# Value products of the full attention layers in two halves of the query columns, and transposed scores in the order of heads 0 to 3

**Profile.** How to read it: one execution, slowest core, us unless ns; L and a number is a source line. 1 busy time by engine, 2 the same in 40 slices (tenths; PEclk the granted TensorE clock), 3 DMA queues, 4 the chain that set the end, 5 groups by cost and what they waited for, 6 DMA issues and landing times. The chain is left out here.

```text
span 3051.4 us, 43992 instructions
## 1 busy us (share of the span) xinstructions
PE 2722.9 (89%) x16108; PEld 1061.9 (35%) x16156; DVE 2292.8 (75%) x2994; ACT 1830.6 (60%) x3729; POOL 530.3 (17%) x847
## 2 busy tenths in 40 slices
PE   5989898999999998789968999999987889968778
PEld 2447443122222222533322222222225533326336
DVE  5466555999999995577758999999973767755893
ACT  2212323588888886446645888888874746646203
POOL 0000001101100110122312111011001322322671
PEclk9997999799999998889987999999998989989889
DMA  3210122300000000221113000000000221110000
GB/s 114 84 61 2 53 87 60 113 19 20 20 20 20 20 11 24 76 62 48 39 33 135 20 20 19 17 17 19 20 18 21 69 65 42 39 32 28 0 0 15
DMA packets 72256, 120.79 MB, mean 40 GB/s; under 512 B 16993, under 2 KB 44129, under 8 KB 68874
## 3 DMA queue, kind: packets, MB, share of 16 engines
q1 hardware_dynamic: 72042, 117.98, 12.0%
HBM read 94.45 MB, written 23.48 MB: 39 GB/s over the span
## 5 line engine op out<-in xcount | busy, mean ns | idle before, releaser
L1306 DVE TENSOR_REDUCE arena<-ps 128x1 f32<-128x1024 f32 (+7 forms) x1536 | 1567.6, 1064 | 215.7 <-PE ps L934 137.7
L1184 ACT ACTIVATE arena<-ps 128x512 f32<-128x512 f32 (+3 forms) x2816 | 1382.6, 572 | 389.9 <-PE ps L996 339.2
L928 PE MATMUL ps<-arena 61*128 61x512 bf16 (+4 forms) x2816 | 940.8, 382 | 40.2 <-DVE arena L1306 14.8
L996 PE MATMUL ps<-arena 64*128 64x512 bf16 (+4 forms) x2768 | 738.2, 373 | 69.8 <-ACT arena L1184 41.3
L954 PE MATMUL ps<-arena 128*32 128x512 f32 (+3 forms) x5632 | 716.7, 581 | 0.6 <-POOL arena L1265 0.3
L996 PEld LDWEIGHTS ps<-arena 64*128 64x128 bf16 (+1 forms) x2816 | 206.9, 95 | 788.4 <-ACT arena L1184 553.4
L928 PEld LDWEIGHTS ps<-arena 61*128 61x128 bf16 (+1 forms) x2816 | 260.9, 96 | 343.1 <-DVE arena L1306 283.2
L347 PE MATMUL ps<-xnT,moe_up 128*128 128x512 f32 x448 | 215.5, 606 | 0.0
L1234 POOL TENSOR_TENSOR arena<-arena,ones 16x128 bf16<-16x128 f32 x96 | 42.7, 445 | 952.0 <-ACT arena L1169 901.7
L463 ACT ACTIVATE arena<-ps 128x512 f32<-128x512 f32 x112 | 66.6, 597 | 206.9 <-PE ps L347 206.9
L533 DVE TENSOR_TENSOR arena<-arena,ps 128x512 f32<-128x512 f32 x112 | 76.6, 686 | 147.3 <-ACT arena L463 120.6
(11 more groups left out here) (227 smaller groups left out, 2504.9 us busy)
## 6 DMA issues: line engine op xcount, KB each, us to landing
arena<-m_w SPq DMA_DIRECT2D x40, 256.0 KB, 3.1
arena<-f_q SPq DMA_DIRECT2D x60, 144.0 KB
arena<-f_k SPq DMA_DIRECT2D x180, 48.0 KB
arena<-in_w SPq DMA_DIRECT2D x4, 2048.0 KB
arena<-a_q SPq DMA_DIRECT2D x14, 576.0 KB
arena<-a_k SPq DMA_DIRECT2D x42, 192.0 KB
a_q<-arena SPq DMA_DIRECT2D x44, 96.0 KB, 2.0
a_k<-arena SPq DMA_DIRECT2D x44, 96.0 KB, 2.0
```

Of the source, the lines that this page charges most:

```text
L928: last = nc.tensor.matmul(at[:, k0 // CHUNK, 0:n], score_rows(Qop[par], j, slice(q0, q0 + P)), score_rows(Kop[par], j, slice(k0, k0 + n)), ...
L996: nc.tensor.matmul(ps[:, ring_bank(item), off:CHUNK], shifted_rows(Kop[par], j, slice(kb * P, (kb + 1) * P)), shifted_rows(Qop[par], j, sl ...
L1184: nc.scalar.activation(pr[:, (at % 2) * 4 + j, off:CHUNK], ps[:, ring_bank(item), off:CHUNK], ACT.Exp).then_inc(s.ex, 1)
L1306: nc.vector.tensor_reduce(mq[:, half, j * 4 + qb:j * 4 + qb + 1], src, AXX, ALU.max).then_inc(s.sread, 1)
```

**Timings so far.**

- median of 3 runs: 3053.76 us (3047.24 to 3057.17)
- profiled execution, its own time: 3053.12 us
- its span: 3051.4 us
- PE busy: 2722.9 us (89%)
- DVE busy: 2292.8 us (75%)
- ACT busy: 1830.6 us (60%)
- L954, value products: 716.7 us, 5632 instructions
- L996, transposed scores: 738.2 us, 2768 instructions
- L928, scores: 940.8 us, 2816 instructions
- L1306, row maxima: 1567.6 us, 1536 instructions

**Reference program.**

```python
def _L1_ffn_ref(x, ln_g, ln_b, wq, wk, wv, wo, gate_w, w1, b1, w2, b2):
    H = 32
    ...
    q = (xn @ wq).reshape(B, S, H, hd)
    k = (xn @ wk).reshape(B, S, H, hd)
    v = (xn @ wv).reshape(B, S, H, hd)
    att = jnp.einsum('bqhd,bkhd->bhqk', q, k) / np.float32(np.sqrt(hd))
    p = jax.nn.softmax(att, axis=-1)
    o = jnp.einsum('bhqk,bkhd->bqhd', p, v).reshape(B, S, D) @ wo + x
    ...
```

**Patch.** The four value products of a step, 512 query columns wide, become eight of 256 columns in the full layers: the first four are issued after the second transposed score tile and its score piece, the other four at the step's end. Those of the first key block of a half, which start the accumulation, stay whole at the step's end. In the full layers the transposed scores go in the order of heads 0, 1, 2, 3 instead of 0, 2, 1, 3, for TensorE and for ScalarE; the score order stays 2, 0, 3, 1. The causal layers are unchanged.

```diff
-            ST_ORDER = [0, 2, 1, 3] if SIDES == 2 else [0, 1, 2, 3]
+            ST_ORDER = [0, 1, 2, 3]
...
-                def attend(u, vpar, at):
+                def attend(u, vpar, at, half=None):
                     qc, kb, off = steps[at]
-                    pe.wait_ge(s.ex, u * 4 * NS + 4 * at + 4 + 3)
+                    if half == 0 and kb == 0:
+                        return
+                    cols = slice(off, CHUNK) if half is None or kb == 0 else \
+                        slice(half * (CHUNK // 2), (half + 1) * (CHUNK // 2))
+                    if half != 1 or kb == 0:
+                        pe.wait_ge(s.ex, u * 4 * NS + 4 * at + 4 + 3)
...
                     for j in range(GROUP):
-                        last = nc.tensor.matmul(ps[32 * j:32 * j + 32, O_BANK, off:CHUNK],
+                        last = nc.tensor.matmul(ps[32 * j:32 * j + 32, O_BANK, cols],
                                                 vx[vpar][:, kb, j, :],
-                                                pr[:, (at % 2) * 4 + j, off:CHUNK],
+                                                pr[:, (at % 2) * 4 + j, cols],
                                                 start=kb == 0, stop=at in ends,
                                                 tile_position=(0, 32 * j), skip_group_check=True)
-                    last.then_inc(s.av, 1)
+                    if half != 0:
+                        last.then_inc(s.av, 1)
...
+                        def values_behind(half):
+                            if at:
+                                attend(u, par, at - 1, half)
+                            elif u:
+                                attend(u - 1, (par + 2) % 3, NS - 1, half)
+
                         for i, j in enumerate(ST_ORDER):
...
                             if (SIDES == 2 or i % 2) and todo:
                                 run(todo.pop(0))
+                            if full and i == 1:
+                                values_behind(0)
                         while todo:
                             run(todo.pop(0))
-                        if at:
-                            attend(u, par, at - 1)
-                        elif u:
-                            attend(u - 1, (par + 2) % 3, NS - 1)
+                        values_behind(1 if full else None)
```

**Estimate beforehand.** The prediction took VectorE's row maxima in the full layers, 96% busy, as the bound, with only its gaps winnable: 52 us at most, three quarters of it counted, 39 us, giving 3015 us, range 2997 to 3046.

**Effect.** The kernel now needs 1.5% less time.

After the change the kernel takes 2999.78 us, the median of four runs (2989.95 to 3024.68); before it took 3050.5 us beside them. The ratio is 0.9849, 95% interval [0.9822, 0.9876]. The profiled execution took 2989.95 us, its span is 2988.2 us; the profile after thus shows the quickest of the four.

The account below looks back on a forecast made before the run.

Parts of the forecast that it names:

- The bound that was named: Full attention layers: VectorE's row maxima set the pace, 96% busy; only gaps of 0.82 us per half unit can be won.
- The wait of 0.55 us for VectorE: Just before the value block at a step's end: the second score tile waits 0.55 us, so the block runs late.
- The sum: Two full layers, 16 units of two halves: 64 x 0.82 = 52 us at most, three quarters counted, 39 us.
- the term of the layers: Gain in the two full attention layers from shorter VectorE gaps: 39 us counted, of 52 us at most.
- The head order: Full layers: the new order puts transposed score and score in opposite row halves throughout; no size of its own given.
- The second start of the value products: Four more products per step, restarting the FP32 block: 0.1 to 0.2 us of TensorE, which shorter waits should cover.
- That the block has to be cut: Value block of 1.06 us at a step's end, cut into two of about 0.53: scores trail freed banks half as much.

**Why the forecast of 3015 us was right, and by which reasons it was not.**

**The main cause.** In the full layers a step held two chains of nearly the same length, and the whole block of value products, 1.00 us, stood in both; the change takes 0.42 us of it out of each (0.57 in place of 0.99 us from the block's start to the next transposed score), and halves of units went from 19.89 to 18.77 us. The first chain runs through ScalarE: the first transposed score, its exponential, the fourth transposed score that needs the first one's bank (the ring has three), the block behind it, the next step's first transposed score. The second runs through VectorE: a score waits until VectorE has read the one two places before, the block stands behind the score's second piece, and the next scores behind the block. One step in the timeline of the kernel before (L996 transposed scores, L928 scores, L1184 exponentials, L954 value products):

```profile
1102.18 0.39 PE L996 MATMUL ps<-arena 64*128 64x512 bf16 x1
...
1102.60 2.06 ACT L1184 ACTIVATE arena<-ps 128x512 f32<-128x512 f32 x4 [0.33 <-PE ps L996]
...
1103.25 0.09 PEld L996 LDWEIGHTS ps<-arena 64*128 64x128 bf16 x1
...
1103.29 0.38 PE L928 MATMUL ps<-arena 61*128 61x512 bf16 x1
...
1103.60 1.06 PE L954 MATMUL ps<-arena 128*32 128x512 f32 x8
1104.59 0.09 PEld L996 LDWEIGHTS ps<-arena 64*128 64x128 bf16 x1 [0.84 <-ACT arena L1184]
```

The exponential that begins at 1102.60 lasts 0.60 us, the fourth transposed score's weights load 0.05 us behind its end, and the block of 1 us runs only then: 2.41 us from 1102.18 to 1104.59. VectorE released the second score at 1103.06 after 0.55 us of waiting, its second piece follows at 1103.29, and the block begins 0.31 us behind that. So the two chains end within 0.04 us of each other. The changed kernel does half of the block earlier, while TensorE would wait. One of its half steps, and the one place in a half of a unit where a score still waits for VectorE:

```profile
1082.37 0.64 PE L959 MATMUL ps<-arena 128*32 128x256 f32 x8
...
1082.94 0.39 PE L1008 MATMUL ps<-arena 64*128 64x512 bf16 x1
1082.94 0.39 PE L928 MATMUL ps<-arena 61*128 61x512 bf16 x1
...
1083.16 0.38 PE L1008 MATMUL ps<-arena 64*128 64x512 bf16 x1
1083.17 0.38 PE L928 MATMUL ps<-arena 61*128 61x512 bf16 x1
...
1083.47 0.64 PE L959 MATMUL ps<-arena 128*32 128x256 f32 x8
...
1088.40 0.09 PEld L928 LDWEIGHTS ps<-arena 61*128 61x128 bf16 x1 [0.49 <-DVE arena L1317]
```

Half a block and two pairs side by side, 1.10 us from block to block, 2.21 us a step, and no wait between them. The chain through the bank is now 0.42 + 0.60 + 0.05 + 0.32 + 0.57 = 1.96 us. A longer one, in which the first half of the block waits for the exponentials of the step before, comes to an estimated 0.42 + 1.1 + 0.04 + 0.57 = 2.13 us, with the links that were measured with the whole block moved to the middle of the step. What bounds a regular step is now VectorE: the starts of its reductions lie 1.131 us apart, 2.26 us for the two of a step. TensorE gains 0.05 us a step on it and gives that back in the first step of a half, in the wait of 0.49 us. The two layers are 68 us shorter.

Both chains had to be shortened. With the head order changed alone the first score's second piece came 0.22 us earlier, which shortens the chain through VectorE; the fourth transposed score still waited for ScalarE, and the time stayed at 3048.72 us. With half of the exponentials left out on top of that, the block whole and in its old place, the kernel took 2988.55 us. So with the new order the chain through ScalarE is shown to be the bound. That both bind with the old order is read from the timeline; no run takes the one through ScalarE away alone.

**The bound that was named.** The forecast said that VectorE's row maxima set the pace, 96% busy, and that only the gaps shown in its timeline, 0.82 us in a half, could be won. That step failed. The timeline merges instructions whose gaps are small: in its unbroken stretches every second reduction before the change started 1.25 to 1.27 us behind the other, where back to back it is 1.131 in the changed kernel (12 reductions in 13.67 us, the last of them 1.21 us long). VectorE's floor for 16 reductions is 16 x 1.131 = 18.10 us and not 19.08, and the room was 1.79 us a half, not 0.82. The wait of 0.55 us for VectorE, on which the forecast built, was real, and the block did stand behind it; but the fourth transposed score, released by ScalarE, came as late (its weights at 1103.25, the score's second piece at 1103.29). The forecast saw ScalarE only where it has other work besides, not as a link in every step. With the head order alone the score's second piece could have started 0.15 us ahead of the fourth transposed score (an estimate: 1092.66 + 0.23 against 1093.04 us), and the time stayed, 3048.72 us.

**The sum.** The forecast took 0.82 us for each of the 64 halves of units in the two layers and counted three quarters of it, 39 us, from 3053.76 us. Measured, 1.12 us a half in the 60 halves in which VectorE reduces (the last unit of each layer has no next one) is 67 us, near the 68 us of the two layers. Against this the four timed runs gained 50.7 us in the median. So the term of the layers was too small by 29 us, some 17 us that were lost against this (5 of them in the profiled execution) were not foreseen, and the forecast time came out 15 us too high. That it came so near is in part luck: the two errors go against each other.

**What was given back.** Outside the two layers the profiled execution lost 5 us on balance. Behind the second full layer a stretch of 194 us at a granted clock of 0.87 became 201 us at 0.81, that is, more of it at 1.2 and less at 2.4 GHz; behind the first, 147 us became 150 at 0.83 both times. A part of this is not the clock alone: these stretches hold the last unit of a layer, which has no next scores, and its first steps behind the first layer took 4.85 us each before (1180.87 to 1185.72 us) and take 5.10 us after (1141.47 to 1146.57 us), at a granted clock of 0.50 both times. Over whole executions, the four runs after the change had 0.937, 0.934, 0.932 and 0.923 and took 2992.0, 2990.0, 3007.6 and 3024.7 us; 26 runs of the kernel before had 0.937 to 0.944. The slowest runs are those with the lowest clock. That the change brings the lower clock is likely but no run isolates it, and why it falls stays open; with the new order, the block whole and half of the exponentials left out, the clock was 0.940 to 0.943 and the spread under 3 us.

**The head order.** The forecast took it as an aid. It is a condition: with the old order and the halves the kernel took 3137.97 us, 2.9% more than before, as three of the four products between two half blocks then want the same row half of TensorE's array and take three turns (1.32 us from block to block in place of 1.10), and TensorE is itself the bound. With the new order and without the halves nothing changed. The gain belongs to both together.

**The second start of the value products.** The forecast estimated 0.1 to 0.2 us a step, without a row for it, and expected it to be covered. From the block's start to the next transposed score is 0.57 us for a half and 0.99 for the whole, so two halves cost 0.15 us more. It is covered: with it TensorE takes 2.21 us a step, less than VectorE's 2.26. With both halves together at the step's end the cost is not there (1.00 us from the block's start to the next transposed score), and the kernel took 3046.74 us, no change; so it goes with the bf16 products that stand between the halves.

**That the block has to be cut.** The forecast said this, for another reason. Moved whole to the middle of the step the block made the kernel slower, 3162.47 us: there it waits for the fourth exponential of the step before, which gives 2.56 us a step.

The Trainium skill, "Perfetto Trace Analysis", section "Optimization Strategy", advises to find for a gap the semaphore that is waited on and the instruction that updates it, and to make that start sooner or end earlier. The trace agrees with it when this is done on TensorE for the wait that ended last (0.29 us for ScalarE ahead of the fourth transposed score, with the head order alone changed); done on VectorE's gaps alone it led to half of the cause.

**What to carry to other kernels.**

An engine at 95% in a timeline of merged stretches is not yet the bound: compare the distance of its starts with the shortest distance that the trace holds, and follow the chain around one step until it closes on itself. Then look for a second chain of the same length: shortening one of two shows nothing in the time, as the head order alone did here. A long block that stands behind a wait lengthens every chain through that wait; cut it and put a piece where the queue waits anyway, but count first whether the other products still pair up around it.

**What was not expected of the hardware.**

Products on different row halves (the upper and lower 64 rows of TensorE's array) did not start in the order in which they are issued. In the kernel before, the second piece of the first score is issued ahead of the third transposed score, but its record starts at 1102.631 us, 0.22 us behind that one's 1102.411, which ran beside the second transposed score on the other row half. This is how the old order needed few turns with the block at the step's end. Past the FP32 block, which takes all rows, it was not seen: with the halves and the old order none of the products issued behind a half block in the stretch shown started ahead of it. The Trainium skill, "TensorE: Matmul & The Clock Gate", section "The mechanism", states that matmuls start and end in program order ("strict FIFO, no reordering"); these records differ, and the measurement decides.
